# A two-layer gated cross-attention kernel: a new opening, row maxima spread by products instead of a transfer, and weight means taken by a product in a later stage

## The chip, the cores and the metric

The kernel runs on one core of a Trainium2 chip. The metric is the device time of one execution in microseconds (us), lower being better, as the median of several runs.

The core has five engines with one instruction stream each: PE (TensorE, the products), DVE (VectorE), ACT (ScalarE), POOL (GpSimd) and SP (SyncE, here only for transfers). They meet through semaphores alone. Products are written to PSUM, which has eight banks of 128 partitions x 512 words; all else lives in SBUF with 128 partitions. Transfers (DMA) are issued by SP, ACT or POOL and run beside the engines.

## What is computed

Eight sequences of 56 tokens (`x`, width 128, 448 tokens in all) look at eight contexts of 1500 rows (`ctx_1024`, width 128). Cut to what matters, the reference is

```python
x = x + tanh(g_xattn[0]) * L0_xattn(layernorm(x), ctx, ctx, ...)   # 16 heads of width 8
x = x + tanh(g_ffn[0])   * L0_ffn(layernorm(x), ...)               # 8 experts, the best one is taken
x = x + tanh(g_xattn[1]) * L1_xattn(ctx, ctx, layernorm(x), ...)   # one head of width 128
x = x + tanh(g_ffn[1])   * L1_ffn(layernorm(x), ...)               # ternary weights, conv over 3 tokens, silu

# L0_xattn: q = Q@Wq+bq, k = K@Wk+bk, v = V@Wv+bv, split in 16 heads
scores = einsum('bhqd,bhkd->bhqk', q, k) / sqrt(8)
out = softmax(scores) @ v                                # then @ Wo + bo

# L1_ffn, its weights: ternary, scaled by the mean of their absolute values
scale = 1.0 / clip(mean(abs(w)), 1e-5)
wq = clip(round(w * scale), -1, 1) / scale
```

## The kernel before, in words

**Stages.** In order: an opening (about 46 us), a loop over the eight contexts of the first attention (`body(b)` for b = 0 to 6 and `body_7`), the end of that attention, the eight experts, the second attention by four pairs of contexts, and the last feed-forward. PE has work in all of them, and each engine's program is one hand-written order; whatever is late on one engine stops the others at a semaphore.

**The first attention.** For context b the scores come as 12 tiles of 125 keys (`scores(b, t)`, L420 to L436): each is four products of 97 rows. The 97 rows are stacked: `k_st` holds for each group of four heads the rounded key (rows 0 to 31 and again 32 to 63), the rest that rounding left, `k_lo` (64 to 95), and a row of ones (96); `q_st` holds `q_hi`, `q_lo`, `q_hi` and, in row 96, minus the largest score of each of the 896 columns (16 heads x 56 tokens). Rounded by rest, this gives nearly full precision with fast products, and row 96 subtracts the maximum inside the product. ACT then takes the exponential (`probs`, L891), and `values` (L387) multiplies with the values.

**Copies.** `k_st` and `q_st` are filled by DMA from SBUF to SBUF, 12 copies of 32 partitions each for the keys (187.5 KB each, L271) and 12 for the queries (28 KB each, L280). SP issues all of them for context b + 1 during `body(b)`, then the load of a later context into `ctx_nat` (750 KB, L285), and last the row of maxima (L288). For context 0 POOL issues the 12 query copies (L1465).

**The row of maxima.** `row_chunks(b, ...)` (L438 to L452) makes, during context b, the 21 blocks of plain scores of context b + 1 (7 tiles of 128 query columns by 3 chunks of 500 keys), in two banks by turns. DVE reduces each block (`row_maxima`, L1140), then the three per tile (`negmax`, 128 x 7, L1145). PE transposes `negmax` to 7 x 128 (`transpose_maxima`, L457), ACT copies that to `negrow` (L869), and SP transfers it into row 96 of `q_st` (L288). `scores(b + 1, 0)` waits for it through the semaphore `q_stacked0` or `q_stacked1`. In front of those scores PE has only the last values of context b, two blocks for the next maxima and the transposes `T(b + 1, 0)`. `denominators` (L395) goes to the other of the two banks right behind the transpose.

**The opening.** SP loads `x`, the packed `early` weights (400 KB) and contexts 0 and 1 whole. DVE normalises the 448 tokens, PE transposes them, makes all queries in one product, then for context 0 all three transposed chunks (L369), all three key chunks (L361), and after that for context 1 the pieces T, V, K between the 21 blocks of context 0's maxima. DVE makes the rest `k_lo` of both contexts between its reductions (L1159). POOL makes the block-diagonal queries `qd_hi` and `qd_lo` (L1445).

**Experts.** Per expert PE has four up products and four down products, each in three parts, and one product that spreads the choice of expert with a weight whose step is 0 (`pick`, L651, once per expert). DVE and POOL split hiddens and weights. In the same stretch DVE takes the absolute sums of the two last weights (L1268) behind expert 0, POOL adds them over the partitions with `partition_all_reduce` (L1524) between its weights of expert 4, and DVE waits for that (`w_mean`) before it goes on to the hiddens of expert 2. DVE rounds the weights (`ternary`) behind experts 5 and 6.

## Time and profile before

| | us |
|---|---|
| median of 3 runs | 418.18 (415.97 to 420.46) |
| the profiled execution | 416.78 |
| its span, first to last instruction | 415.0 |
| PE busy in it | 335.6 (81%) |
| DVE busy | 234.6 (57%) |
| ACT busy | 212.0 (51%) |
| POOL busy | 106.3 (26%) |

The mean clock that TensorE was granted is 0.875 of the full 2.4 GHz. How to read it: a busy time is a sum over stages with different limits, and a PE at 81% can still be what ends each stage. What counts is where PE stands still, what ended that, and whether it goes on at the full or the half clock. Names in rows: "idle before <-releaser" in square brackets is the time for which the engine had nothing and what ended it; "issue" is a wait for which the profile has no releaser; PEld is the weight load; SPq, ACTq and POOLq rows are transfers being issued.

### The profile page before, as it was taken

How to read it: one execution, taken by the hardware profiler on the slowest of the kernel's cores; microseconds unless marked ns; L12 is line 12 of the kernel's file. 1: busy time of each engine (PE TensorE's matmuls, PEld its weight loads, DVE VectorE, ACT ScalarE, POOL GpSimd, SP SyncE). 2: the span in 40 equal slices, each digit the busy share in tenths (PEclk: the TensorE clock that was granted, in tenths of full speed). 3: DMA queues.
4: the chain of work that ended last, by engine and by line, in shares of the span. 5: the costliest groups of instructions: out<-in, count | busy, mean ns of one | idle time of the engine just before them, and what ended most of it. 6: DMA issues, size and time to landing. Idle time of an engine off the chain costs nothing.

```text
span 415.0 us, 7909 instructions
## 1 busy us (share of the span) xinstructions
PE 335.6 (81%) x3202; PEld 264.3 (64%) x3202; DVE 234.6 (57%) x452; ACT 212.0 (51%) x330; POOL 106.3 (26%) x119
## 2 busy tenths in 40 slices
PE   7794599798897997979969898489679968998235
PEld 6461586676786876758858677377558753567124
DVE  3495165266564565655646624758667951234695
ACT  1432266365664664646636556367636743444553
POOL 2840543413334224134210002603238010000000
PEclk9698599699899998998989999669968987999755
DMA  4395931992915718439166262330000000000000
GB/s 135 146 219 153 206 114 68 224 242 94 212 35 159 158 57 201 90 107 201 36 173 144 69 232 93 133 130 10 0 1 0 2 0 0 2 2 2 1 0 22
DMA packets 14452, 40.14 MB, mean 97 GB/s; under 512 B 3640, under 2 KB 7536, under 8 KB 14416
## 3 DMA queue, kind: packets, MB, share of 16 engines
q1 hardware_dynamic: 13072, 36.18, 32.5%
q0 software_dynamic: 1344, 3.46, 3.2%
q8 instruction: 25, 0.41, 0.4%
q14 instruction: 11, 0.09, 0.1%
HBM read 18.13 MB, written 0.23 MB: 44 GB/s over the span
## 4 chain that ended last, share of the span: by engine, by line
PE 60%; DVE 17%; issue 9%; ACT 7%; DMA 5%; POOL 2%; SPq 0%; DVEq 0%; ACTq 0%; POOLq 0%
PE banks L432 10%; PE bank L387 10%; PE bank L452 10%; PE bank L375 6%; DVE rowmax L1140 5%; PE banks L696 3%; ACT probs L891 2%; PE bank L491 2%; DMA ctx_nat<-ctx_in 2%; DMA q_st<-negrow 2%; PE bank L804 2%; DVE xn L1076 1%; PE banks L633 1%; PE bank L655 1%; PE banks L361 1%
## 5 line engine op out<-in xcount | busy, mean ns | idle before, releaser
L1140 DVE TENSOR_REDUCE rowmax<-bank 128x1 f32<-128x500 f32 x168 | 108.7, 675 | 71.4 <-PE bank L452 70.0
L891 ACT ACTIVATE probs<-banks 125x896 f32<-125x896 f32 x96 | 86.0, 916 | 65.8 <-PE banks L432 45.0
L432 PE MATMUL banks<-q_st,k_st 97*125 97x224 f32 x384 | 64.7, 301 | 26.7 <-issue 16.6
L432 PEld LDWEIGHTS banks<-q_st,k_st 97*125 97x125 f32 x384 | 58.4, 207 | 35.5 <-issue 28.2
L452 PE MATMUL bank<-k_hi,qd_hi 128*128 128x500 f32 x168 | 74.0, 477 | 3.4 <-DVE rowmax L1140 1.7
L387 PE MATMUL bank<-probs,v_aug 125*18 125x112 f32 x1536 | 41.5, 260 | 2.9 <-ACT probs L891 2.8
L387 PEld LDWEIGHTS bank<-probs,v_aug 125*18 125x18 f32 x1536 | 35.4, 98 | 12.1 <-ACT probs L891 9.6
L452 PEld LDWEIGHTS bank<-k_hi,qd_hi 128*128 128x128 f32 x168 | 32.2, 204 | 16.6 <-DVE rowmax L1140 12.0
L1478 POOL CAST k_hi<-k_f 128x500 fp32r<-128x500 f32 x18 | 10.8, 600 | 88.8 <-ACT k_f L880 88.8
L1504 POOL TENSOR_TENSOR w_lo<-w_sb,w_hi 128x512 fp32r<-128x512 f32 x16 | 22.1, 1396 | 33.1 <-DVE w_hi L1182 25.4
L375 PEld LDWEIGHTS bank<-early,ctx_T 128*125 128x125 f32 x168 | 26.9, 232 | 2.6 <-ACT v_aug L849 1.3
L375 PE MATMUL bank<-early,ctx_T 128*125 128x128 f32 x168 | 28.3, 324 | 0.0
L1224 DVE TENSOR_TENSOR h_lo<-h_f,h_hi 128x448 fp32r<-128x448 f32 x32 | 23.2, 741 | 5.9 <-ACT h_f L944 5.5
L1445 POOL TENSOR_TENSOR qd_hi<-q_hi,early 128x896 fp32r<-128x896 f32 x8 | 13.5, 1691 | 41.6 <-DMA q_st<-negrow 36.0
L944 ACT ACTIVATE h_f<-banks,late 128x448 f32<-128x448 f32 x32 | 20.2, 632 | 7.6 <-PE banks L635 4.6
L1480 POOL TENSOR_TENSOR k_lo<-k_f,k_hi 128x500 fp32r<-128x500 f32 x18 | 22.6, 1255 | 1.4
L941 ACT ACTIVATE h_hi<-banks,late 128x448 fp32r<-128x448 f32 x24 | 15.2, 635 | 13.2 <-PE banks L635 13.0
L849 ACT ACTIVATE v_aug<-bank 125x512 f32<-125x512 f32 x21 | 12.7, 603 | 16.2 <-PE bank L375 16.2
L1109 DVE RECIPROCAL recip<-bank 128x224 f32<-128x224 f32 x8 | 12.5, 1557 | 10.1 <-PE bank L395 10.1
L491 PE MATMUL bank<-ctx_T,early 128*128 128x500 f32 x36 | 18.2, 586 | 0.0
L1380 DVE TENSOR_REDUCE den<-banks 128x1 f32<-128x1500 f32 x4 | 6.9, 1721 | 19.2 <-PE banks L696 19.2
L840 ACT ACTIVATE ctx_T<-bank 128x500 f32<-128x500 f32 x18 | 10.5, 585 | 12.7 <-PE bank L369 12.7
(244 smaller groups left out, 533.6 us busy)
## 6 DMA issues: line engine op xcount, KB each, us to landing
k_st<-k_hi SPq DMA_DIRECT2D x64, 187.5 KB, 4.1
ctx_nat<-ctx_in SPq DMA_DIRECT2D x10, 750.0 KB
k_st<-k_lo SPq DMA_DIRECT2D x32, 187.5 KB, 4.1
ctx<-ctx_in SPq DMA_DIRECT2D x6, 750.0 KB
w_sb<-w_in POOLq DMA_DIRECT2D x1, 2048.0 KB, 14.9
q_st<-qd_hi SPq DMA_DIRECT2D x56, 28.0 KB
late<-late_in POOLq DMA_DIRECT2D x1, 861.5 KB, 5.3
q_st<-qd_lo SPq DMA_DIRECT2D x28, 28.0 KB
```

The lines of the kernel that those rows point to most:

```text
L375: last = mm(m[0:KT, D * i:D * i + D], ctx_T[:, n % 2, KT * t:KT * t + KT], ea("wv"), start=True, stop=True)
L387: last = mm(bank[OBANK][32 * j:32 * j + VW, at:at + VC], v_aug[0:KT, b % 2, t, g, :], probs[0:KT, (NT * b + t) % RING, VC * g:VC * g + VC] ...
L432: last = mm(bank[2 * (t % 2) + g // 2][0:KT, GC * (g % 2):GC * (g % 2) + GC], k_st[0:97, par, g, KT * t:KT * t + KT], q_st[0:97, par, GC * ...
L452: mm(bank[SBANK + u % 2][:, 0:CH], qd_hi[:, o, 128 * c:128 * c + 128], k_hi[:, o, CH * m:CH * m + CH], start=True, stop=True).then_inc(sem ...
L491: mm(bank[MBANK][:, 0:CH], ea("wk"), ctx_T[:, b % 2, CH * j:CH * j + CH], start=True, stop=True)\
L891: A(probs[0:KT, (NT * b + t) % RING, :].rearrange("p (a c) -> p a c", a=2), ps_all[0:KT, 2 * (t % 2):2 * (t % 2) + 2, 0:2 * GC], ACT.Exp). ...
L941: A(h_hi[:, n % (LAG + 1), :], bank[n % 4][:, 0:NTOK], ACT.Gelu, bias=b1).then_inc(sem("h_hi"), 1)
L944: A(h_f[:, n % 4, :], bank[n % 4][:, 0:NTOK], ACT.Gelu, bias=b1).then_inc(sem("gelu_done"), 1)
L1140: V.tensor_reduce(rowmax[:, u:u + 1], bank[SBANK + u % 2][:, 0:CH], AX.X, ALU.max)\
L1224: V.tensor_tensor(h_lo[:, n % (LAG + 1), :], h_f[:, n % 4, :], h_hi[:, n % (LAG + 1), :].bitcast(fp32), ALU.subtract)\
L1480: G.tensor_tensor(k_lo[:, par, at], k_f[:, par, at], k_hi[:, par, at].bitcast(fp32), ALU.subtract)\
L1504: G.tensor_tensor(lo[:, e % 3, :], w, hi[:, e % 3, :].bitcast(fp32), ALU.subtract).then_inc(sem(name), 1)
```

## The change

- **Opening.** Context 0 is loaded in three pieces of 250 KB, `early` in two parts by ACT (the first 203 KB hold what the first products need). The tokens are normalised, transposed and multiplied in two parts (112, then 336). Each chunk of context 0 goes through transposes and keys as it comes; the blocks of maxima begin as soon as the first keys are there, by key chunk first. `k_lo` of contexts 0 and 1 moves from DVE to POOL. The copies for context 0 are issued by three engines: SP those of `qd_hi` and `k_hi`, ACT those of `k_lo`, POOL those of `qd_lo`. The row of ones in `k_st` is written by DVE and POOL instead of a DMA.
- **Row of maxima.** `spread_maxima`: seven products whose weight is one column of `negmax` repeated 128 times and whose moving side is the identity; each gives 128 of the maxima in every partition. ACT copies 512 and DVE 384 of partition 96 straight into `q_st`. Transpose, `negrow` and transfer go. `denominators` moves behind `scores(b, 11)` and `K(b, 2)` and waits for DVE's copy.
- **Loads.** `late` goes one body later, its `woslot` part two bodies later, and the 2 MB of first expert weights as four pieces over four bodies instead of one transfer.
- **Weight means.** The absolute sums are taken in the second attention, added over the partitions by a product with `ones`, and the weights are rounded there, behind `pair_max(1)` and `pair_max(2)`.
- **A filler.** 26 products of 128 columns whose result nobody uses (`keep_warm`), ahead of the transposes for the experts' layernorm.

```diff
 # SP, opening
-            sp.dma_start(early[:, :], early_d).then_inc(sem("early_loaded"), 16)
-            for n in range(2):
-                sp.dma_start(ctx_nat[0:KT, n, :], ctx_v[n, :, :]).then_inc(sem(f"ctx_loaded{n}"), 16)
+            for j, name in enumerate(("ctx_first0", "ctx_first1", "ctx_loaded0")):
+                at = slice(TPC * D * j, TPC * D * (j + 1))
+                sp.dma_start(ctx_nat[0:KT, 0, at], ctx_v[0, :, at]).then_inc(sem(name), 16)
+            sp.dma_start(ctx_nat[0:KT, 1, :], ctx_v[1, :, :]).then_inc(sem("ctx_loaded1"), 16)
...
 # SP, every body
-                if rows:
-                    sp.wait_ge(sem("negrow_done"), b + 2)
-                    sp.dma_start(q_st[96:97, o, :].bitcast(fp32).rearrange("a (m c) -> a m c", m=RT),
-                                 negrow[:, :].bitcast(fp32)).then_inc(sem(f"q_stacked{o}"), 16)
...
 # PE
-            def transpose_maxima(b):
+            def spread_maxima(b):
                 pe.wait_ge(sem("max_done"), b + 2)
-                tp(bank[SBANK][0:RT, 0:128], negmax[:, :], ident).then_inc(sem("max_T"), 1)
+                for c in range(RT):
+                    ins = mm(bank[SBANK + c // 4][:, 128 * (c % 4):128 * (c % 4) + 128], negmax[:, c:c + 1].to_broadcast([128, 128]),
+                             ident_r[:, :], start=True, stop=True)
+                    if c == 3:
+                        ins.then_inc(sem("max_row_a"), 1)
+                ins.then_inc(sem("max_row_v"), 1)
...
-                transpose_maxima(b)
-                if b > 0:
-                    pe.wait_ge(sem("row_done"), SROWS * (b + 1) + SROWS - 1)
-                    denominators(b - 1, bank[5])
+                spread_maxima(b)
                 scores(b, 11)
                 K(b, 2)
+                if b > 0:
+                    pe.wait_ge(sem("row_placed_v"), b + 2)
+                    denominators(b - 1, bank[5])
...
+            pe.wait_ge(sem("att0_added"), 1)
+            keep_warm(26, bank[4])
             transpose_x("ln1")
...
 # ACT, then DVE
-                A(negrow[:, :], bank[SBANK][0:RT, 0:128], ACT.Copy).then_inc(sem("negrow_done"), 1)
+                A(q_st[96:97, (b + 1) % 2, 0:512], bank[SBANK][96:97, :], ACT.Copy).then_inc(sem("row_placed_a"), 1)
+                V.tensor_copy(q_st[96:97, (b + 1) % 2, 512:HQ], bank[SBANK + 1][96:97, 0:HQ - 512]).then_inc(sem("row_placed_v"), 1)
...
 # DVE, experts
             hidden_and_weights(0)
             mix(0)
-            for i, name in enumerate(("fw1", "fw2")):
-                V.tensor_reduce(wsc[:, i:i + 1], la(name), AX.X, ALU.add, apply_absolute_value=True)\
-                    .then_inc(sem("w_abs"), 1)
-            hidden_and_weights(1)
-            mix(1)
-            dve.wait_ge(sem("w_mean"), 1)
...
+            for e in range(1, E):
+                hidden_and_weights(e)
                 mix(e)
-                if e == 5:
-                    ternary(0, "fw1", fw1_q)
...
 # DVE, second attention
             pair_max(0)
+            weight_means()
             for p in range(NB // 2 - 1):
                 pair_max(p + 1)
+                if p == 0:
+                    ternary(0, "fw1", fw1_q)
+                if p == 1:
+                    ternary(1, "fw2", fw2_q)
                 pair_output(p)
...
 # POOL
+            G.memset(k_st[96:97, 0, 2:4, :].bitcast(fp32).rearrange("p g k -> p (g k)"), 1.0).then_inc(sem("k_ones_high"), 1)
...
-                if e == 4:
-
-                    pool.wait_ge(sem("w_abs"), 2)
-                    G.partition_all_reduce(wsc[:, 2:4], wsc[:, 0:2], 128, bass.bass_isa.ReduceOp.add).then_inc(sem("w_mean"), 1)
```

How PE's order moves in the opening. Before, from the filler on (L323 transposes tokens, L342 is the query product, L369 transposes context, L361 is a key product, L452 a block of maxima):

```order
L336 MATMUL banks<-ones 128x128 x13
L323 MATMUL bank<-early,xn 128x112 x4
L342 MATMUL bank<-x_T,early 128x448
L369 MATMUL banks<-early,ctx_nat 128x125 x12
L361 MATMUL banks<-ctx_T,early 128x500 x3
L452 MATMUL bank<-k_hi,qd_hi 128x500 x2
L369 MATMUL banks<-early,ctx_nat 128x125 x4
```

And in the changed kernel (L356 transposes tokens, L350 is the query product, L365 transposes context, L360 is a key product, L457 a block of maxima):

```order
L344 MATMUL banks<-ones 128x128 x13
L356 MATMUL bank<-early,xn 128x112
L365 MATMUL banks<-early,ctx_nat 128x125 x4
L350 MATMUL bank<-x_T,early 128x112
L365 MATMUL banks<-early,ctx_nat 128x125 x4
L360 MATMUL banks<-ctx_T,early 128x500
L365 MATMUL banks<-early,ctx_nat 128x125 x4
L360 MATMUL banks<-ctx_T,early 128x500
L457 MATMUL bank<-k_hi,qd_hi 128x500 x2
L360 MATMUL banks<-ctx_T,early 128x500
```

The first block of maxima now stands behind two of the three key products and one of the four token transposes; the other three transposes and the second query product (336 columns) come between the 4th and the 5th block.

How PE's order moves at the end of a body (here of `body(1)`). Before (L387 is `values`, L457 the transpose of the maxima, L395 the denominators, L432 scores, L491 a key product):

```order
L387 MATMUL bank<-probs,v_aug 18x112 x32
L457 MATMUL bank<-early,negmax 7x128
L395 MATMUL bank<-o_cur,early 128x224
L432 MATMUL banks<-q_st,k_st 125x224 x4
L491 MATMUL bank<-ctx_T,early 128x500
```

And in the changed kernel, the same place (L384 `values`, L466 the seven spreading products, L436 scores, L360 a key product, L392 the denominators):

```order
L384 MATMUL bank<-probs,v_aug 18x112 x32
L466 MATMUL bank<-ident_r,negmax 128x128 x7
L436 MATMUL banks<-q_st,k_st 125x224 x4
L360 MATMUL bank<-ctx_T,early 128x500
L392 MATMUL bank<-o_cur,early 128x224
```

Seven products stand where one transpose stood, and the denominators moved behind the scores and the key product.

How POOL's order moves at the start. Before (ISA is an instruction of POOL's own program; L1425 and L1427 make the inverse root of the variances, L1445 the diagonal queries):

```order
L1430 MEMSET woslot 128x512
L1431 MEMSET magic 128x1
L1425 ISA
L1425 TENSOR_SCALAR rstd<-meanvar 112x4
L1427 TENSOR_TENSOR rstd<-rstd,minus_half 112x4
```

And in the changed kernel (L1508 and L1510 make the inverse root, L1536 the diagonal queries, L1543 the rest of the keys):

```order
L1513 MEMSET woslot 128x512
L1514 MEMSET magic 128x1
L1517 MEMSET k_st 1x3000
L1508 ISA
L1508 TENSOR_SCALAR rstd<-meanvar 112x1
L1510 TENSOR_TENSOR rstd<-rstd,minus_half 112x1
L1508 TENSOR_SCALAR rstd<-meanvar 112x3
L1510 TENSOR_TENSOR rstd<-rstd,minus_half 112x3
L1536 TENSOR_TENSOR qd_hi<-q_hi,early 128x896
L1536 TENSOR_TENSOR qd_lo<-q_lo,early 128x896
L1543 TENSOR_TENSOR k_lo<-k_f,k_hi 128x500 x3
```

A fill of 3000 words in one partition now stands ahead of the ISA row, and three key rests behind the diagonal queries.

## Rows read from the trace of the kernel before

**Rows 1.** The page's groups: line engine op, out<-in, xcount | busy, mean ns | idle before, releaser.
```profile
L1445 POOL TENSOR_TENSOR qd_hi<-q_hi,early 128x896 fp32r<-128x896 f32 x8 | 13.5, 1691 | 41.6 <-DMA q_st<-negrow 36.0
```

**Rows 2.** The chain in order of time: start us, us, what.
```profile
71.73 3.97 issue
...
102.18 2.62 issue
...
129.75 2.35 issue
...
211.22 3.06 issue
```

**Rows 3.** Timeline of the opening: start us, us, engine, line, op, out<-in, count, [idle<-releaser].
```profile
1.15 5.91 PE L336 MATMUL banks<-ones 128*128 128x128 f32 x26 [1.15 <-POOL ones L1429]
...
11.61 2.76 PE L369 MATMUL banks<-early,ctx_nat 125*128 125x125 f32 x12 [1.56 <-DMA ctx_nat<-ctx_in]
...
17.90 1.01 PE L452 MATMUL bank<-k_hi,qd_hi 128*128 128x500 f32 x2
...
35.87 0.17 DVE L1145 TENSOR_REDUCE negmax<-rowmax 128x7 f32<-128x21 f32 x1
...
46.32 1.15 PE L432 MATMUL banks<-q_st,k_st 97*125 97x224 f32 x4 [8.43 <-DMA q_st<-negrow]
```

**Rows 4.** Windows: stretch, length, busy PE, PEld, DVE, ACT, POOL, clock, DMA share, GB/s.
```profile
12.00:14.00 2.00, 2.00 (x12) 2.00 (x11) 0.00 (x0) 1.01 (x2) 1.92 (x2) 0.50 0.32 135
70.65:82.00 11.35, 7.38 (x33) 6.70 (x33) 3.70 (x7) 3.49 (x5) 5.12 (x4) 0.71 0.87 204
128.67:139.60 10.93, 8.49 (x48) 7.42 (x48) 6.18 (x10) 5.79 (x8) 4.16 (x3) 0.84 0.87 206
270.34:277.00 6.66, 6.03 (x22) 5.32 (x23) 2.78 (x9) 3.77 (x6) 0.00 (x0) 0.51 0.32 130
```

**Rows 5.** Timeline of SP: transfers as they are issued, around the end of a body.
```profile
65.97 0.48 SPq L285 DMA_DIRECT2D ctx_nat<-ctx_in  x1
67.81 0.77 SPq L288 DMA_DIRECT2D q_st<-negrow  x1
...
102.01 1.58 SPq L271 DMA_DIRECT2D k_st<-k_hi  x2
...
119.93 0.59 SPq L280 DMA_DIRECT2D q_st<-qd_lo  x1
```

**Rows 6.** Timeline of POOL and DVE in the opening.
```profile
1.03 0.53 POOL L1430 MEMSET woslot<- 128x512 f32 x1
...
5.17 0.22 POOL L1425 TENSOR_SCALAR rstd<-meanvar 112x4 f32<-112x4 f32 x1 [3.58 <-DVE meanvar L1070]
...
31.56 1.25 DVE L1140 TENSOR_REDUCE rowmax<-bank 128x1 f32<-128x500 f32 x2
...
35.23 0.73 DVE L1159 SCALAR_TENSOR_TENSOR k_lo<-banks,early,k_hi 128x500 fp32r<-128x500 f32 x1
```

**Rows 7.** Timeline of PE: a value piece at the full clock.
```profile
27.72 1.04 PE L375 MATMUL banks<-early,ctx_T 128*125 128x128 f32 x8
```

**Rows 8.** Timeline of the experts: PE's product with a weight of step 0, and POOL.
```profile
293.17 0.47 PE L651 MATMUL bank<-chosen_T,pick 8*128 8x448 f32 x1
...
315.41 0.46 PE L651 MATMUL bank<-chosen_T,pick 8*128 8x448 f32 x1
...
320.88 0.47 PE L651 MATMUL bank<-chosen_T,pick 8*128 8x448 f32 x1
```
**Rows 9.** Timeline of POOL in the experts.
```profile
299.26 0.41 POOL L1524 PARTITION_ALL_REDUCE wsc<-wsc  x1 [5.96 <-issue]
...
307.64 2.86 POOL L1504 TENSOR_TENSOR w_lo<-w_sb,w_hi 128x512 fp32r<-128x512 f32 x2 [7.41 <-issue]
```

**Rows 10.** Timeline: ahead of the experts, and DVE's first maximum of the second attention.
```profile
270.34 1.01 PE L323 MATMUL bank<-early,xn 112*128 112x112 f32 x4 [4.63 <-DVE xn L1076]
...
348.92 1.72 DVE L1380 TENSOR_REDUCE den<-banks 128x1 f32<-128x1500 f32 x1 [8.77 <-PE banks L696]
```

More of the change, by code:

```diff
@@ L182, in flamingo_kernel, with row_block @@
         w2_v = w2_d.rearrange("e (c p) d -> p e c d", p=128)
[L187 to L188 removed]
         SROWS = RT * NCH
[L191 to L195 removed]
+        OPENING = [("T", 1, 0, 2), ("T", 1, 1, 3), ("T", 1, 2, 0), ("K", 1, 0, 1), ("K", 1, 1, 2), ("K", 1, 2, 3),
+                   ("V", 0, 0, 0), ("V", 0, 1, 1), ("V", 0, 2, 2)]
         def k_part(part, n, j):
[L200 to L202 removed]
+            if part == "hi":
+                return (sem("k_hi_first"), j + 1) if n == 0 else (sem("k_hi_done"), NCH * (n - 1) + j + 1)
+            return sem("k_lo_done"), NCH * n + j + 1
+        def row_block(b, u):
+            return (u % RT, u // RT) if b < 0 else (u // NCH, u % NCH)
         def at_work(b):
@@ L225, in q_count @@
         def q_count(b):
-            return 16 * 13 * (b // 2 + 1) - (0 if b % 2 else 16 * 12)
+            return 16 * 12 * (b // 2 + 1) - (0 if b % 2 else 16 * 12)
         def act_rounds(n):
@@ L317, in _, with keep_warm @@
             mm, tp = nc.tensor.matmul, nc.tensor.transpose
+            def keep_warm(n, m):
+                for _ in range(n):
+                    mm(m[:, 0:128], ones[:, :], ones[:, :], start=True, stop=True)
             def transpose_x(name):
@@ L511, in body @@
                 row_chunks(b, 0, 2)
-                T(b, 0)
+                if b > 0:
+                    T(b, 0)
+                else:
+                    Vp(b, 0)
                 scores(b, 0)
@@ L516, in body @@
                 row_chunks(b, 3, 4)
-                Vp(b, 0)
+                if b > 0:
+                    Vp(b, 0)
+                else:
+                    T(b, 0)
                 row_chunks(b, 4, 5)
@@ L575, in body_7 @@
                 values(b, 8, 12)
-            queries()
-            first_steps()
+            opening()
             for b in range(NB - 1):
@@ L892, in exponentials @@
                       ps_all[0:KT, 2 * (t % 2):2 * (t % 2) + 2, 0:2 * GC], ACT.Exp).then_inc(sem("exp_done"), 1)
-            queries()
-            first_steps()
+            opening()
             for b in range(NB):
-                T(b, 0)
+                if b > 0:
+                    T(b, 0)
+                else:
+                    Vp(b, 0)
                 exponentials(b, 0, 2)
-                Vp(b, 0)
+                if b > 0:
+                    Vp(b, 0)
+                else:
+                    T(b, 0)
                 exponentials(b, 2, 4)
@@ new lines, in key_low, with key_parts @@
+            def key_low(n, j):
+                at = slice(CH * j, CH * j + CH)
+                pool.wait_ge(sem("k_f_done"), NCH * n + j + 1)
+                pool.wait_ge(*k_part("hi", n, j))
+                G.tensor_tensor(k_lo[:, n % 2, at], k_f[:, n % 2, at], k_hi[:, n % 2, at].bitcast(fp32), ALU.subtract)\
+                    .then_inc(sem("k_lo_done"), 1)
+            def key_parts(n):
+                b = n - 2
+                for j in range(NCH):
+                    at = slice(CH * j, CH * j + CH)
+                    pool.wait_ge(sem("k_f_done"), NCH * n + j + 1)
+                    if j == 0 and b >= 0:
+                        pool.wait_ge(sem(f"k_stacked{b % 2}"), 16 * 12 * (b // 2 + 1))
+                        pool.wait_ge(sem("row_mm"), SROWS * (b + 1))
+                    G.tensor_copy(k_hi[:, n % 2, at], k_f[:, n % 2, at]).then_inc(sem("k_hi_done"), 1)
+                    key_low(n, j)
```

393 lines of the change are left out of this document (228 added, 165 removed).

## The prediction

> **What bounds the kernel now.** I read the page first: PE is busy 81% of the span, DVE 57%, so PE's idle time and its clock are what there is to win. Among the costly groups one stands out, POOL waiting 36.0 us in all for a transfer of 3.5 KB, the row of maxima `q_st<-negrow` [rows 1]. Then the chain of waits in order of time, to see what that transfer does to the end: "issue", time in which PE stood still and no releaser is named, ends at the first scores of a context six times, 3.97, 2.62, 2.35 (three like it, 2.2 to 2.4) and 3.06 us [rows 2]. Then the timeline of the opening: the first scores start at 46.32 after 8.43 us of waiting for the row of maxima, though the last maximum was ready at 35.87 + 0.17 [rows 3]. So the row of maxima, 3.5 KB, costs 10 us there. Windows tell the rest. After each of those waits PE goes on at the half clock: the stretch from 70.65 to 82 has a mean grant of 0.71, that from 128.67 to 139.6 0.84, with all DMA engines busy (0.87, some 205 GB/s), while a context load alone uses a share of 0.32 at 135 GB/s [rows 4]. SP's timeline names the culprit of the waits: the 750 KB load of a context is issued at 65.97, the row of maxima behind it at 67.81, and the scores start at 75.7. The row queues behind the load [rows 5].
>
> **The opening.** Before, the first block of maxima came at 17.90 and the last maximum at 36.04, 18.1 us later [rows 3]. PE can't transpose before its filler ends at 1.15 + 5.91 = 7.06. The context's transposes began at 11.61, released by the load; a third of it needs 256 KB at 135 GB/s = 1.9 us, so it should be there about 4 us earlier, before PE is free. What decides is then the first 112 tokens. POOL now fills 3000 words of one partition first: 512 took 0.53, so 3.1 us, to about 4.8. Then comes its ISA row and the inverse root. Before, this ISA row lay inside a gap of 3.58 us that DVE's variances ended, so it costs between 0 and 3.6 [rows 6]. That puts the tokens at PE between 7.1 and 10; I take 8.6. From there to the first block my walk through the order has transposes and ACT's copies (1.2), the query product (0.3), DVE's three short steps (1.0), POOL's `qd_hi` (1.7 [rows 1]) and hand-overs (0.7), 4.9 in all, with the key chunks beside it: 13.5, bounds 12 to 15.
>
> The 21 blocks cost DVE 0.63 to 0.68 each, 14.2 at most. Three of the six `k_lo` of 0.73 lay inside the old stretch and three ahead of the first maximum [rows 6]; all go to POOL. Against that, the last key product and the second query part with its waits on ACT come in between, and PE's pieces between pairs of blocks remain. From below 14.2, from above 18.9 (my walk with every wait in it); I take 17.5, so the last maximum at 31.0. Then seven spreading products (0.9), a copy (0.6, as other steps of 512 columns), two blocks and a value piece (1.04 [rows 7]) and the scores: 34.5. Bounds 29.4 and 37.5. Gain 46.3 - 34.5 = **11.8**. The copies for context 0 are 2.25 MB, 11 us at 205 GB/s; SP can start at about 16, so they land near 28, under cover of the maxima. Without the wait PE doesn't start `body(0)` at the half clock, about 2 us; gain **2.0** (0 to 2.4).
>
> **The ends of bodies.** The six waits go: 3.97 + 2.62 + 3 x 2.35 + 3.06 = **16.7**. Behind PE at this point nothing else is late: keys and queries were stacked during the body, the context is loaded long before. What comes late next is `exp(11)`, as before. The half clock goes too: a grant of 0.71 over 11.35 us is 6.6 us at the half clock, 0.84 over 10.93 is 3.5; half of each is work that would be quicker, 3.3 + 5 x 1.75 = 12.0. DVE's blocks limit part of that stretch, so I take 0.7 of it, **8.4** (0 to 12).
>
> The spreading costs in every body. One single-pass product of 128 columns is not in the trace; a product of 128 columns in two passes costs 1.04 / 4 = 0.26 [rows 7], and the product with a step-0 weight 0.47 for 448 columns [rows 8]. From below 0.05 each, from above 0.26. I take 0.15: 7 x 0.15 = 1.05 less the transpose's 0.28, about 0.8 with the copies' effect, times 7 = **-5.6** (0 to -11). ACT copies 512 instead of 128 columns, 0.35 more, beside `scores(b, 11)`. The denominators come 1.7 us later; DVE's reciprocal (1.56) then ends about when `values(8..12)` does, so block 1 of the next body waits at most 0.3.
>
> **The experts.** From one step-0 product to the next an expert takes 320.88 - 315.41 = 5.47 us when nothing is late; from 293.17 to 315.41 two experts took 22.24 [rows 8]. In there POOL stood still for 5.96 us ahead of `partition_all_reduce` and for 7.41 ahead of the next `w_lo`, with nothing to wait for [rows 9]; DVE waited on the sum and PE on both, and PE then ran at the half clock. All of it goes: 22.24 - 10.94 = **11.3**. At least the first hold (about half) is sure. The Trainium skill (GPSIMD Engine Reference, 2.1 Instruction dispatch) says that the first call of a freshly loaded POOL routine pays about 6 us for loading its code; the 5.96 agrees, and by this rule both holds vanish, as in my sum.
>
> The two rounded weights and their sums are eight DVE steps on 512 columns, about 0.6 each (a maximum over 500 costs that [rows 6]), two to four of them per pair of contexts, in a stage where DVE has one maximum of 1.72 and little else per pair [rows 10]; PE gets one short product, and a pair's maximum and exponentials stand between it and the values that wait for its answer: **-0.3**. If that cover were gone, 5. The filler: PE is free at 270.34 - 4.63 = 265.7 and was wanted at 270.34 [rows 10]. 13 such products took 5.91 [rows 3], so 26 take 11.8 at the half clock and, by 0.23 each at the full one, 6.0. I take 7.5 (three us at the half clock, then full): 2.9 late. In return the 6.66 us behind it, at 0.51 of the clock [rows 4], shrink by up to 3.0. Net **0**, bounds -4.5 to +1.4. The spread loads I count at nothing: nobody waited for them, and their pieces lie beside the bodies.
>
> **Sum.** 11.8 + 2.0 + 16.7 + 8.4 - 5.6 + 11.3 - 0.3 = 44.3. Against the profiled execution, 416.8 - 44.3 = 372.5; the median of the runs is 1.4 above that execution, so 374.
>
> **Rivals.**
> - *Copies become the bound.* Per body SP issues 12 key and 12 query copies, from 102.01 to 120.5, 18.5 us [rows 5]; with landing about 22 us from a start 0.4 ahead of the body, in bodies of 24.5 instead of 27.3 (the distance of two scores' starts, 104.80 to 132.10 [rows 2]). The margin is 2 us, and four bodies get 0.5 MB of expert weights on top (2.5 us at 205 GB/s). If it is used up, each of 6 bodies waits 1 to 2 us and cools again: +6 to +15, so 385. The Trainium skill (DMA: Bandwidth & Descriptors, Issuing engines are not separate DMA queues) says that transfers issued by different engines run on the same 16 DMA engines and save issue time alone. Here the share of 0.87 during the copies agrees. By it the three queues of the opening save issuing only. For: shares of 0.87. Against: no copy was waited for before. 15%.
> - *POOL's code is paid in the open.* If the ISA row at the start costs what the row ahead of `partition_all_reduce` shows, 5.96, the tokens come at 4.8 + 6.0 + 1 = 11.8 instead of 8.6: +3.2, so 377, inside my range. The Trainium skill's page named above (GPSIMD) gives the same 6 us. Against it stands the gap of 3.58. 15%.
> - *The clock doesn't come back.* Short waits are left at every end (for `exp(11)`) and in the opening; if they suffice to halve the clock, the 8.4 and 2.0 stay away and the filler costs 4.5: +15, so 389. Against it: at the full clock the other waits inside a body were of that size too, and the half clock came behind the long one. 8%.
> - *Slower than before.* The seven products read one column 128 times, and two copies and POOL's 6000-word fill touch one partition. If a spreading product cost 0.9 us or more, each body would lose 7 x 0.9 = 6.3, with the opening 50 us, and the gain is gone: 420 or more. It decides from 0.9 per product; the 0.47 of a step-0 weight with 448 columns [rows 8] speaks against it. 2%.
> - *The change doesn't do what it says*, because the wait at the scores is not the row's but the query copies': then only the opening and experts gain, about 22, so 396. Against it: in SP's order the query copies stand ahead of the load, the row alone behind it [rows 5]. 3%.
>
> My own course has 57%. Range 360 to 389: down to where the opening reaches its lower bound (5), the clock gives all 12 (3.6) and the spreading is cheap (4); up through the first three rivals. Runs of this kernel lie within about 1% of each other, so 1% is what can be told from no change. Faster by over 1%: 0.96; within 1%: 0.02; slower by over 1%: 0.02.
>
> **What would show it.** Right: first scores at about 34.5; the row of maxima absent from the chain; a first product of each body's scores with no "issue" ahead of it; bodies of 24 to 24.5 us with a clock near 1.0; step-0 products 5.5 us apart for all experts; spreading products of 0.1 to 0.2 each. Wrong: scores that wait on a DMA of `q_st` or `k_st`, a half clock behind the body ends, first maxima later than 15, or experts with a POOL gap left.

## The result, and the profile after

| | before | after |
|---|---|---|
| median, us | 417.1 (4 runs beside those of after) | 376.63 (375.97 to 377.49, 4 runs) |
| after / before | | 0.902, 95% interval 0.896 to 0.908 |
| profiled execution, its span | 416.8, 415.0 | 377.5, 375.7 |
| PE busy | 335.6 (81%) | 324.5 (86%) |
| mean granted clock | 0.875 | 0.945 |

374.0 was forecast, 360 to 389 as range. The page of the changed kernel, first the busy times, then the chain by engine, then the costliest groups:

```profile
PE 324.5 (86%) x3306; PEld 256.5 (68%) x3306; DVE 248.8 (66%) x459; ACT 215.6 (57%) x334; POOL 122.8 (33%) x126
...
PE 57%; DVE 25%; ACT 8%; issue 6%; DMA 2%; ACTq 1%; POOL 1%; SPq 0%; DVEq 0%
...
L1228 DVE TENSOR_REDUCE rowmax<-bank 128x1 f32<-128x500 f32 x168 | 108.5, 675 | 38.5 <-PE bank L457 37.1
...
L457 PE MATMUL bank<-k_hi,qd_hi 128*128 128x500 f32 x168 | 70.7, 458 | 10.0 <-DVE rowmax L1228 8.1
```

No group waits for the row of maxima any more [rows 1], and PE waits for DVE instead, 8.1 us. PE's waits, as us in total, times, longest, show that 4.9 of these are one wait:

```profile
PE bank L457 <- DVE rowmax L1228: 8.1, 7, 4.9
...
PE bank L705 <- DVE chosen_y L1327: 2.3, 3, 0.9
...
PE banks L365 <- DMA ctx_nat<-ctx_in: 1.4, 2, 0.8
```

The timeline shows where it lies. This is the start of `body(0)` on POOL, DVE and PE:

```profile
31.66 5.10 POOL L1588 MEMSET k_st<- 1x6000 f32 x1
...
32.04 0.57 DVE L1185 TENSOR_SCALAR q_f<-bank,early 128x336 f32<-128x336 f32 x1
32.64 4.30 DVE L1186 CAST q_hi<-q_f 128x336 fp32r<-128x336 f32 x1
36.98 0.51 DVE L1187 TENSOR_TENSOR q_lo<-q_f,q_hi 128x336 fp32r<-128x336 f32 x1
...
30.41 1.00 PE L466 MATMUL bank<-ident_r,negmax 128*128 128x128 f32 x7
...
33.19 0.67 PE L436 MATMUL banks<-q_st,k_st 97*125 97x224 f32 x4
38.75 0.76 PE L457 MATMUL bank<-k_hi,qd_hi 128*128 128x500 f32 x1 [4.88 <-DVE rowmax L1228]
```

DVE's rounding of 336 columns takes 4.30 us and ends with POOL's fill of one partition (31.66 + 5.10 = 36.76). The reductions stand behind it on DVE, and PE stands at the next block. The windows tell what follows (columns as in [rows 4]):

```profile
38.80:50.00 11.20, 11.09 (x77) 9.44 (x81) 7.43 (x12) 6.17 (x8) 4.13 (x4) 0.77 0.79 162
...
61.00:85.00 24.00, 23.74 (x321) 19.77 (x324) 14.82 (x25) 16.52 (x24) 9.94 (x10) 1.00 0.69 170
...
133.00:157.00 24.00, 23.39 (x312) 19.48 (x311) 17.14 (x26) 15.74 (x23) 9.69 (x9) 1.00 0.72 165
```

Behind the wait PE goes on at a mean grant of 0.77. From `body(1)` to `body(5)` it has all of the clock and is busy 97 to 99% of the time; the stretches at 0.71 and 0.84 [rows 4] are gone.

Where the 39.3 us of the span went, by marks that both timelines have (first scores of contexts 0, 1, 7; first product with the step-0 weight; the sum of the tokens behind the experts, `x_tok` on DVE), in us:

| stretch | before | after | gain | forecast |
|---|---|---|---|---|
| start to first scores | 46.32 | 33.19 | 13.1 | 11.8 |
| `body(0)` | 29.38 | 30.56 | -1.2 | 7.5 |
| `body(1)` to `body(6)` | 161.02 | 143.08 | 17.9 | 14.0 |
| `body_7` to first step-0 product | 45.50 | 43.82 | 1.7 | 0 |
| experts | 52.83 | 43.73 | 9.1 | 11.3 |
| second attention to the end | 79.95 | 81.32 | -1.4 | -0.3 |

The forecasts of the bodies are the terms 2.0, 16.7, 8.4 and -5.6, laid to their bodies: 2.0 + 3.97 + 0.7 x 3.3 - 0.8 = 7.5 for `body(0)`, the rest for the others.

### The profile page after: what moved, and what is told of

Its sections match the earlier page's. It is cut to its first block, busy times and chain, and to the rows that moved or that the text cites. A ratio compares the mean times of both kernels' runs of the same rounds, so it can differ in the third digit from the quotient of the medians.

```text
span 375.7 us, 8185 instructions
## 1 busy us (share of the span) xinstructions
PE 324.5 (86%) x3306; PEld 256.5 (68%) x3306; DVE 248.8 (66%) x459; ACT 215.6 (57%) x334; POOL 122.8 (33%) x126
## 4 chain that ended last, share of the span: by engine, by line
PE 57%; DVE 25%; ACT 8%; issue 6%; DMA 2%; ACTq 1%; POOL 1%; SPq 0%; DVEq 0%
PE bank L457 9%; PE bank L384 8%; PE banks L436 8%; DVE rowmax L1228 6%; PE bank L371 5%; PE bank L360 4%; PE banks L746 4%; DVE recip L1196 3%; DMA ctx_nat<-ctx_in 2%; PE bank L861 2%; DVE h_lo L1307 2%; PE bank L466 2%; PE bank L325 2%; ACT probs L970 1%; DVE o_all L1198 1%
## 5 line engine op out<-in xcount | busy, mean ns | idle before, releaser
L457 PE MATMUL bank<-k_hi,qd_hi 128*128 128x500 f32 x168 | 70.7, 458 | 10.0 <-DVE rowmax L1228 8.1
L436 PE MATMUL banks<-q_st,k_st 97*125 97x224 f32 x384 | 60.4, 288 | 1.6 <-ACT probs L970 1.4
L436 PEld LDWEIGHTS banks<-q_st,k_st 97*125 97x125 f32 x384 | 53.5, 193 | 8.3 <-ACT probs L970 4.3
L457 PEld LDWEIGHTS bank<-k_hi,qd_hi 128*128 128x128 f32 x168 | 30.3, 193 | 24.1 <-issue 13.6
L384 PE MATMUL bank<-probs,v_aug 125*18 125x112 f32 x1536 | 41.5, 260 | 1.3 <-ACT probs L970 1.3
L384 PEld LDWEIGHTS bank<-probs,v_aug 125*18 125x18 f32 x1536 | 35.4, 98 | 8.1 <-ACT probs L970 5.0
L1554 POOL CAST k_hi<-k_f 128x500 fp32r<-128x500 f32 x21 | 12.6, 600 | 84.8 <-ACT k_f L899 84.8
L1543 POOL TENSOR_TENSOR k_lo<-k_f,k_hi 128x500 fp32r<-128x500 f32 x24 | 30.0, 1251 | 4.1 <-ACT k_f L899 1.0
L1307 DVE TENSOR_TENSOR h_lo<-h_f,h_hi 128x448 fp32r<-128x448 f32 x32 | 28.1, 895 | 3.0 <-ACT h_f L1028 2.5
L371 PEld LDWEIGHTS bank<-early,ctx_T 128*125 128x125 f32 x168 | 21.0, 187 | 2.3 <-ACT v_aug L916 1.3
L371 PE MATMUL bank<-early,ctx_T 128*125 128x128 f32 x168 | 22.2, 274 | 0.0
L1508 POOL TENSOR_SCALAR rstd<-meanvar 112x4 f32<-112x4 f32 (+3 forms) x6 | 1.4, 234 | 54.6 <-DVE meanvar L1154 54.6
L916 ACT ACTIVATE v_aug<-bank 125x512 f32<-125x512 f32 x21 | 12.7, 602 | 11.4 <-PE bank L371 11.4
L360 PE MATMUL bank<-ctx_T,early 128*128 128x500 f32 x36 | 18.1, 585 | 0.0
L1458 DVE TENSOR_REDUCE den<-banks 128x1 f32<-128x1500 f32 x4 | 6.9, 1722 | 16.6 <-PE banks L746 16.6
L907 ACT ACTIVATE ctx_T<-bank 128x500 f32<-128x500 f32 x18 | 10.6, 588 | 12.4 <-PE bank L365 12.4
```

The costliest lines, as they stand in the source:

```text
L360: mm(m[:, 0:CH], ea("wk"), ctx_T[:, n % 2, CH * j:CH * j + CH], start=True, stop=True).then_inc(sem("k_mm"), 1)
L371: last = mm(m[0:KT, D * i:D * i + D], ctx_T[:, n % 2, KT * t:KT * t + KT], ea("wv"), start=True, stop=True)
L384: last = mm(bank[OBANK][32 * j:32 * j + VW, at:at + VC], v_aug[0:KT, b % 2, t, g, :], probs[0:KT, (NT * b + t) % RING, VC * g:VC * g + VC] ...
L436: last = mm(bank[2 * (t % 2) + g // 2][0:KT, GC * (g % 2):GC * (g % 2) + GC], k_st[0:97, par, g, KT * t:KT * t + KT], q_st[0:97, par, GC * ...
L457: mm(bank[SBANK + u % 2][:, 0:CH], qd_hi[:, o, 128 * c:128 * c + 128], k_hi[:, o, CH * m:CH * m + CH], start=True, stop=True).then_inc(sem ...
L1307: V.tensor_tensor(h_lo[:, n % (LAG + 1), :], h_f[:, n % 4, :], h_hi[:, n % (LAG + 1), :].bitcast(fp32), ALU.subtract)\
```

## The experiments

All are edits of the changed kernel, but for e9 and e10, which start from e2's. Times are medians; the ratios are to the kernel before on the same chip, where it ran at 418.0 (e1 to e4), 418.7 (e5 to e8) and 420.2 (e9 to e12). The changed kernel's ratio is 0.902. A ratio's interval is about 1% to either side, so for effects under 4 us the distances in the timelines carry the verdict.

Two stretches differ between profiles without any edit in them, and small gains are to be held against that. The opening and `body(0)` of the kernels that leave them alone (the changed one, e5, e7, e8, e11) reach the first scores of context 1 at 62.5 to 64.4. From the first scores of context 7 to the first step-0 product the kernels with the filler take 43.8 to 46.2 us: the clock falls there in some profiles and not in others (0.50 from 210 to 214 in e9, 0.70 from 230 to 234 in e1, 1.00 throughout in the changed kernel). The bodies between agree within 0.1 us.

**e1: the fill at another place.**

```diff
-            pool.wait_ge(*k_part("lo", 1, NCH - 1))
-            G.memset(k_st[96:97, 1, :, :]...
             for b in range(NB - 2):
                 diagonal(b + 2, 0)
                 diagonal(b + 2, 1)
+                if b == 0:
+                    pool.wait_ge(sem("qd_done"), 3)
+                    G.memset(k_st[96:97, 1, :, :]...
```

> The changed kernel, with POOL's fill of 6000 words (the row of ones for odd contexts) moved behind the diagonal queries of context 2, into a stretch where POOL stood idle for 6.8 us and DVE only reduces maxima out of PSUM. Nothing is left out. Theory (the fill holds DVE): DVE's rounding of 336 query columns takes 0.2 to 0.4 us instead of 4.30, the first block of body(0) starts 4 us earlier, PE keeps the full clock: 5 to 7 us faster than the changed kernel, 370 to 372 us, and DVE's reductions beside the moved fill keep their 0.63 each. Rival (the rounding waits for something else that is due at 36.8, such as a transfer): it still ends at about 36.8 and the time stays at 376 to 377.

372.72 us (369.85 to 377.75), ratio 0.894 (0.884 to 0.904). DVE, POOL and PE in its timeline (the profiled execution is the longest of the four, so its span is not compared):

```profile
32.87 0.34 DVE L1186 CAST q_hi<-q_f 128x336 fp32r<-128x336 f32 x1
...
37.38 5.10 POOL L1592 MEMSET k_st<- 1x6000 f32 x1
...
41.09 0.68 DVE L1228 TENSOR_REDUCE rowmax<-bank 128x1 f32<-128x500 f32 x1 [0.58 <-PE bank L457]
...
38.27 1.10 PE L365 MATMUL bank<-early,ctx_nat 125*128 125x125 f32 x4 [2.14 <-DMA ctx_nat<-ctx_in]
```

The rounding takes 0.34, and a reduction beside the same fill, 41.09, keeps its 0.68: the fill held the cast. The gain by the medians, 3.9 us, is below the 5 to 7 expected, and the full clock that was expected did not come in this profile: PE now meets the load of context 2, which the old wait had hidden, waits 2.14 us for it, and is granted 0.50 from 38 to 42. Its `body(0)` takes 62.36 - 33.41 = 28.95 us, only 1.6 less than in the changed kernel.

**e2: the same fill, another source for the rounding.**

```diff
-                link(V.tensor_copy(q_hi[:, at], q_f[:, at]))
+                link(V.tensor_scalar(q_hi[:, at], bank[m][:, ...], ea("bq"), ..., ALU.add, ALU.mult))   # part 1 only
```

> The changed kernel, the fill where it is; only DVE's rounding of the second query part reads the product in PSUM (same bias and scale) instead of q_f in SBUF. Nothing is left out. The Trainium skill (SBUF - State Buffer, section on who contends) says that a DVE copy or cast between SBUF and SBUF takes a port pair that GpSimd holds for a whole instruction, and that a subtraction of two SBUF operands contends only with a GpSimd operation that reads. Theory (port): the rounding takes about 0.4 to 0.6 us beside the 5.1 us fill, q_lo keeps its 0.5, and the time falls by about 4 to 6 us to 371 to 373, though POOL's diagonal queries still come behind the fill. Rival (the fill slows whatever DVE does beside it): it takes over 2 us and the time stays above 375.

371.66 us, ratio 0.896 (0.886 to 0.906).

```profile
31.09 5.10 POOL L1591 MEMSET k_st<- 1x6000 f32 x1
...
32.08 0.57 DVE L1189 TENSOR_SCALAR q_hi<-bank,early 128x336 fp32r<-128x336 f32 x1
32.69 0.51 DVE L1190 TENSOR_TENSOR q_lo<-q_f,q_hi 128x336 fp32r<-128x336 f32 x1
...
36.61 0.65 PE L365 MATMUL bank<-early,ctx_nat 125*128 125x125 f32 x4 [1.03 <-DMA ctx_nat<-ctx_in]
...
58.28 0.67 PE L436 MATMUL banks<-q_st,k_st 97*125 97x224 f32 x4
```

The fill lies beside all of it and holds none of DVE's steps: 0.57 from PSUM against 4.30 from SBUF. `body(0)` takes 58.28 - 32.63 = 25.65 us instead of 30.56, at a clock of 1.00 (the wait for the load is 1.03 here, not 2.14 as in e1), and the span is 5.4 us shorter, as expected. This agrees with the Trainium skill (SBUF — State Buffer, Who interferes with whom): a cast between SBUF and SBUF can take a port pair that a GpSimd instruction holds to its end, and a subtraction of two SBUF operands is not held by one that only writes; q_lo's 0.51 is the second half of that.

**e3: SP issues the k_lo copies.** The four `act.dma_start(k_st[64:96, ...])` move to SP, behind those of `k_hi`.

> The changed kernel, with the four copies of k_lo for context 0 issued by SP behind those of k_hi instead of by ACT, ahead of the loads of contexts 2 and 3. Nothing is left out. In the changed kernel ACT stood 4.99 us at these four issues. Theory: ACT's evacuation of the second transposed chunk of context 1 comes 3 to 4 us earlier, but the 21 reductions of DVE set the pace there, so that the first scores move from 33.2 to 32 to 33: 0.3 to 1.5 us faster. Rival: SP issues them too late for the first scores, which wait for k_st: slower by up to 3 us.

379.86 us, ratio 0.914 (0.905 to 0.923): slower by about 3 us, the rival's size but not its cause. The first scores came 0.8 us earlier, at 32.39, and did not wait. PE waited later, and `body(0)` takes 66.09 - 32.39 = 33.7 us instead of 30.56:

```profile
23.12 3.33 SPq L294 DMA_DIRECT2D k_st<-k_lo  x4
26.50 1.68 SPq L298 DMA_DIRECT2D ctx_nat<-ctx_in  x2
...
42.65 1.09 PE L369 MATMUL bank<-early,ctx_nat 125*128 125x125 f32 x4 [4.31 <-DMA ctx_nat<-ctx_in]
```

The load of context 2 is issued at 26.50 instead of 23.66, behind the added copies, and PE waits 4.31 us for it. The 4.99 us that ACT spends on these four issues avoid that.

**e4: the row of maxima by transfer again.** One transpose, `negrow`, SP's DMA behind the load, as in the old code; the spread products and both copies go.

> The changed kernel with the row of maxima back by transfer: one transpose of negmax, ACT's copy to negrow, SP's DMA behind the context load; the denominators stay at their new place. Nothing is left out. Forecast from the terms of the prediction (16.7 + 8.4 - 5.6 for the bodies, and the wait of the opening, 8 us with its clock, 2): 27 to 30 us slower than the changed kernel, 403 to 407 us, with waits of 2 to 4 us ahead of each scores(b, 0) and PE at the half clock behind them. Rival (the spread loads had already taken the collision away, or the waits come from the query copies): under 10 us slower.

407.99 us, ratio 0.982 (0.972 to 0.993): 31.4 us slower than the changed kernel. PE's waits (in all, times, longest), then the first scores of contexts 0 and 2, then a window:

```profile
PE banks L444 <- DMA q_st<-negrow: 38.3, 7, 16.4
```

```profile
49.29 1.15 PE L444 MATMUL banks<-q_st,k_st 97*125 97x224 f32 x4 [16.40 <-DMA q_st<-negrow]
...
106.92 1.15 PE L444 MATMUL banks<-q_st,k_st 97*125 97x224 f32 x4 [6.94 <-DMA q_st<-negrow]
```

```profile
49.29:61.30 12.01, 11.90 (x73) 10.24 (x77) 6.86 (x11) 7.14 (x9) 1.82 (x2) 0.74 0.17 52
```

This is 1 us above the forecast, and it falls in other places: up to the first scores of context 7 the profiled execution (34 us longer in all) loses 16.1 us in the opening, where 10 were expected, and 17.6 in the bodies, where the terms made 19.5. Without the spread row the new opening gives nothing: its first scores come at 49.29 against 46.32 before; the row is issued at 31.25 behind two context loads and lands 17.9 us later. So this part is worth more than all the rest together in the new order of loads; in the old order the opening's wait was 8.43 [rows 3].

That the load in front is what holds the row was argued from SP's order, and no run put the row first. One row of e4 speaks for it: that of context 7, the only one with no load ahead, is issued at 237.77, and its scores start at 240.54 without a wait, while the six behind a load took 5.4 to 10.8 us to land. The DMA engines were also less busy there (0.16), so load and queue are not told apart.

**e5: no filler.** `keep_warm(26, ...)` taken out.

> The changed kernel without the 26 filler products ahead of the transposes for the experts' layernorm; nothing that the output needs is left out. In the changed kernel these products take 5.97 us, all at the full clock, and end when the tokens are ready. Theory (the filler costs nothing and keeps the clock): PE stands still for 6 us and goes on at the half clock for some 6 us, as before: 2 to 4 us slower than the changed kernel, 379 to 380. The prediction's term (worth 0, bounds -4.5 to +1.4 for the filler): 376 to 377.

378.30 us, ratio 0.909 (0.898 to 0.921), 1.7 us above the changed kernel, which is within the interval. One window of e5, the same of the changed kernel, then the filler in the changed kernel's timeline:

```profile
240.50:250.60 10.10, 9.69 (x37) 8.00 (x38) 5.91 (x15) 8.09 (x14) 0.00 (x0) 0.70 0.28 116
```

```profile
240.50:250.60 10.10, 8.80 (x45) 6.72 (x45) 6.32 (x16) 8.06 (x14) 0.00 (x0) 1.00 0.32 130
```

```profile
234.48 5.97 PE L325 MATMUL bank<-ones 128*128 128x128 f32 x52
240.49 0.60 PE L331 MATMUL bank<-early,xn 112*128 112x112 f32 x4
```

From the transposes to the first step-0 product it is 251.53 - 239.29 = 12.2 us without and 250.65 - 240.49 = 10.2 with the filler: 2.1 us, the low end of the theory. The filler delays nothing: the transposes start 33.7 us behind the first scores of context 7 in both. But it doesn't always keep the clock. In the profiles of e2 and e10, which have it, the same stretch takes 11.4 us at a grant of 0.85; in the others that have it 10.1 to 10.2 (10.6 in e8, whose edit falls into it). Why is open.

**e6: the spreading twice.** The loop over the seven columns runs two times.

> The changed kernel with all seven spreading products made twice in every body and in the opening, ACT and DVE both waiting for the last one. Nothing is left out. Theory (0.14 us per product, on the path that ends each body): 8 x 7 x 0.14 = 7.8 us, and up to 0.4 per body for ACT's later start: 7 to 11 us slower, 384 to 388. Rival (the spreading is hidden behind other waits): under 3 us slower.

382.90 us, ratio 0.918 (0.907 to 0.930). One body's end:

```profile
82.19 1.78 PE L466 MATMUL bank<-ident_r,negmax 128*128 128x128 f32 x14
```

Seven more products lengthen the row by 0.78 us (1.78 against 1.00), and a body by 0.9 (from the last scores of one to those of the next, 109.05 - 83.80 = 25.25 against 107.38 - 83.03 = 24.35), 0.13 per product with all that hangs on it. Six such bodies are the 5.3 us by which `scores(7, 0)` starts later (212.15 instead of 206.83). The medians differ by 6.3, less than the 7 to 11 expected, because `body(0)` did not get longer: the first scores come 0.96 later, but the last scores of context 0 at 59.39 against 59.53.

**e7: the weight means in the experts.** `partition_all_reduce`, DVE's sums and roundings go back to their old places.

> The changed kernel with the weight means back in the experts: absolute sums behind expert 0, partition_all_reduce on POOL between its weights of expert 4, rounding behind experts 5 and 6. Nothing is left out. Forecast from the prediction's term: POOL stands still for about 6 and about 7 us around that operation, 11 us slower by the term of 11.3, 386 to 389. What the trace of the changed kernel suggests: 3 us less, since there DVE makes the later experts 6.2 to 6.7 us long instead of 5.47, which a POOL that comes late would undo: 7 to 9 us slower, 383 to 386. Rival (only the first hold is real): 4 to 6 us slower. The second attention should be shorter by 0 to 1.5 us without the means in it.

384.50 us, ratio 0.925 (0.917 to 0.933): 7.9 us slower. POOL and PE:

```profile
267.92 0.41 POOL L1626 PARTITION_ALL_REDUCE wsc<-wsc  x1 [5.55 <-issue]
...
275.84 2.86 POOL L1607 TENSOR_TENSOR w_lo<-w_sb,w_hi 128x512 fp32r<-128x512 f32 x2 [6.95 <-issue]
...
262.24 0.47 PE L701 MATMUL bank<-chosen_T,pick 8*128 8x448 f32 x1
...
284.48 0.47 PE L701 MATMUL bank<-chosen_T,pick 8*128 8x448 f32 x1
289.96 0.47 PE L701 MATMUL bank<-chosen_T,pick 8*128 8x448 f32 x1
```

Both holds are back, and two experts take 22.24 us, to the hundredth what [rows 8] show. So the means' own price is the 11.3 of the prediction. But the experts as a whole are only 48.0 - 39.65 = 8.3 us longer (first to last step-0 product), because the later ones run at 5.47 again.

**e8: ACT rounds every hidden.** `act_rounds(n)` returns True.

> The changed kernel with ACT making the rounded hidden h_hi for all four chunks of an expert instead of three; DVE loses one cast of 0.8 us per expert. Nothing is left out. Theory (DVE, slowed by POOL's reads of the same time, ends the experts 4 to 7): step-0 products come 5.5 to 6.0 us apart for all experts, 1 to 3 us faster, 373.5 to 375.5. Rival (ACT, busy 4.5 us of an expert, becomes late, or POOL's own weights are what PE waits for): 376 us or more.

373.96 us, ratio 0.898 (0.890 to 0.907). The six distances between the first seven step-0 products are 5.47 (in the changed kernel the last three were 6.20, 6.69, 6.68), and first to last takes 36.5 instead of 39.6 us: 3.1 of the stretch, 2.7 of the median.

**e9: the load of context 2 first.** On e2's kernel.

```diff
+            sp.wait_ge(sem("t_done"), NCH)
+            sp.dma_start(ctx_nat[0:KT, 0, :], ctx_v[2, :, :]).then_inc(sem("ctx_loaded0"), 16)
             sp.wait_ge(sem("qd_hi_done"), 1)
...
```

> The kernel of e2 (rounding from PSUM), and SP issues the load of context 2 ahead of the copies of qd_hi and k_hi for context 0, as soon as context 0 is transposed (11.7 us), instead of behind them (23.3 us). Nothing is left out. In e2 the first transposes of context 2 waited until 36.61 for this load, and e1's until 38.27. Theory (with the rounding free, this load is what body(0) waits for, late because SP issues it late): no wait on ctx_nat in body(0), scores of context 0 still at 32 to 34, 1 to 3 us faster than e2, 369 to 371. Rival (the load takes the DMA engines from the k_hi copies, which then end the opening): scores later by 1 to 4 us with a wait on k_st, 372 to 375.

376.61 us, ratio 0.911 (0.906 to 0.917): the rival came true, 5 us slower than e2.

```profile
17.23 8.77 SPq L292 DMA_DIRECT2D k_st<-k_hi  x8
...
37.97 1.15 PE L437 MATMUL banks<-q_st,k_st 97*125 97x224 f32 x4 [4.21 <-DMA k_st<-k_hi]
```

The load is off the path, and the copies of `k_hi` are on it: their issue takes 8.77 instead of 7.00 us, and the last one lands 13.2 us after its issue. In either order something is late; the order decides what.

**e10: e9 and e8 together.**

> The kernel of e9 and in the experts ACT makes all four rounded hiddens, as in e8. Nothing is left out. If the three causes are independent their gains add: e2 5.0 (less in the ratio), e8 2.7, and the load's 1 to 3, together 366 to 369. Rival: the gains share one wait, and it stays at e9's time.

374.16 us, ratio 0.906 (0.902 to 0.909), 2.5 us under e9 and 5 above the forecast of 366 to 369: e8's gain stands, e9's loss too. The fastest kernels that ran are thus e1 and e2. e2 with e8's edit would by these numbers come to about 369 us (371.66 - 2.7); it was not run.

**e11: less reading by POOL.** For experts 3 to 7 POOL makes the rest of the second weight in one column only, which leaves that part of the computation out; POOL's other steps stay.

> The changed kernel; POOL's subtraction for the rest of the second expert weight is made on 1 column instead of 512 for experts 3 to 7, so that part of the computation is left out (those products read an older rest). POOL's casts and the subtractions for the first weight stay. Theory (DVE's h_lo takes 1.6 us instead of 0.62 where POOL reads beside it, and that makes DVE the bound): fewer of DVE's h_lo are long, its waits ahead of the down products vanish, step-0 products come 5.47 to 5.6 us apart from the fourth on (6.2, 6.7, 6.7 in the changed kernel), 2 to 3.5 us faster, 373 to 375. Rival (DVE's own number of steps is the bound, POOL beside it plays no part): intervals of 6.7 stay.

373.67 us (2 runs), ratio 0.904 (0.900 to 0.908). The six distances are 5.47 here too. DVE and POOL of e11, then of the changed kernel:

```profile
270.70 1.45 DVE L1307 TENSOR_TENSOR h_lo<-h_f,h_hi 128x448 fp32r<-128x448 f32 x1 [0.18 <-ACT h_f L1028]
...
272.90 0.63 DVE L1307 TENSOR_TENSOR h_lo<-h_f,h_hi 128x448 fp32r<-128x448 f32 x1
...
270.13 1.54 POOL L1615 TENSOR_TENSOR w_lo<-w_sb,w_hi 128x512 fp32r<-128x512 f32 x1 [2.95 <-DVE w_hi L1265]
```

```profile
275.03 1.59 DVE L1307 TENSOR_TENSOR h_lo<-h_f,h_hi 128x448 fp32r<-128x448 f32 x1
...
274.83 1.31 POOL L1614 TENSOR_TENSOR w_lo<-w_sb,w_hi 128x512 fp32r<-128x512 f32 x1
```

The subtraction at 275.03 lies beside POOL's and takes 1.59; with POOL's gone, its counterpart at 272.90 takes 0.63, while the one at 270.70, which still has POOL's first subtraction beside it, takes 1.45. e8 and e11 reach the same 5.47 by two ways, less work for DVE and less beside it.

**e12: the loads together again.**

> The changed kernel with the load of late and its woslot part back in body(0) and all 2 MB of first expert weights issued in body(1). Nothing is left out. The prediction counted their spreading at nothing: 376 to 377. Rival (the copies of the next context, all DMA engines busy, are delayed past the end of their body): 2 MB at some 205 GB/s are 10 us of transfer in one body whose copies have 2 us to spare, so a wait on k_st or q_st ahead of scores(2, 0) or on the next context's load: 3 to 9 us slower, 380 to 386.

381.26 us (376.62 to 383.04), ratio 0.915 (0.898 to 0.933), an interval that reaches down to no difference. The trace decides: there is a wait ahead of `scores(2, 0)` that the changed kernel hasn't, and the clock is lower behind it. A row of the timeline and a window (the changed kernel has 1.00 from 85 to 109):

```profile
89.21 0.67 PE L436 MATMUL banks<-q_st,k_st 97*125 97x224 f32 x4 [2.08 <-issue]
```

```profile
85.00:97.00 12.00, 9.82 (x91) 8.39 (x84) 8.31 (x13) 5.93 (x8) 4.99 (x4) 0.86 0.84 176
```

`body(1)` and `body(2)` together take 114.44 - 63.23 = 51.2 us against 111.74 - 63.75 = 48.0, and `scores(7, 0)` starts at 209.56, 2.7 us later. The rival holds at the lower end of its size. The profile names no releaser for the wait; that it is the copies fits the DMA share of 1.04 from 78 to 82, where the changed kernel has 0.46.

## Why the prediction was right, and where its terms were not

The course was right and the sum 5 us too high (44.3 against 39.3 of the span). Part of that closeness is luck: by the table's rows the forecast was some 7 us too low in three of them and 12 too high in the other three. The time itself was missed by only 2.6, because 1.4 us were added for the runs' median above the profiled execution, and after the change the median lies 0.9 below it. Term by term:

- *The row of maxima* was the cause of the waits; e4 shows it by giving them back. The waits and their clock (16.7 and 8.4) are gone. The 0.7 of the half clock was too careful: `body(1)` to `body(6)` gained 17.9 against 14.0 forecast, and with all of the half clock the forecast would be 16.6. The spreading was sized well: 0.9 per context for seven products (e6), where the prediction took 1.05.
- *The opening*, 11.8 forecast, 13.1 measured. The first tokens reached PE at 7.04 instead of 8.6, and so the first block came at 11.94 instead of 13.5, since POOL's first rows cost nothing: in

```profile
1.72 2.59 POOL L1517 MEMSET k_st<- 1x3000 f32 x1
...
5.62 0.22 POOL L1508 TENSOR_SCALAR rstd<-meanvar 112x1 f32<-112x1 f32 x1 [1.32 <-DVE meanvar L1154]
...
11.94 1.00 PE L457 MATMUL bank<-k_hi,qd_hi 128*128 128x500 f32 x2
...
30.18 0.17 DVE L1233 TENSOR_REDUCE negmax<-rowmax 128x7 fp32r<-128x21 f32 x1
```

  the ISA row ahead of 5.62 hides behind DVE's variances, as the gap of 3.58 [rows 6] suggested; the rival that POOL's code is paid in the open is refuted. The last maximum was there 30.35 - 11.94 = 18.4 us behind the first block, 17.5 were taken.
- *`body(0)`* is the term that failed: 7.5 forecast, -1.2 measured. The prediction saw the fill of 6000 words only as something that touches one partition, and gave it no price of its own and no neighbour. It priced the 3000 words well (3.1 estimated, 2.59 measured), so its length was known; what was missing was the question which of DVE's steps lies beside it. e1 and e2 show that the fill held one cast, and e2 that this, with the half clock behind the wait, cost 4.9 us of this body (30.56 against 25.65). The remaining 3.8 us have two causes in view, and their sizes stay open: in e1 and e2 PE meets the load of context 2, which SP issues at about 23 behind the copies (1 to 2 us, and the clock in e1), and the half clock of the old start, put at 2.0, was an estimate.
- *The experts*, 11.3 forecast, 9.1 measured. The term itself was exact (e7: 22.24 - 10.94). The sign given for it, 5.5 us for all experts, was wrong for the last three: with POOL no longer held up, its reads come beside DVE's subtractions in every expert, DVE becomes the bound and adds 0.7 to 1.2 us per expert, 3.1 in all (e8, e11). Behind the last step-0 product 0.8 came back (4.85 us to `x_tok` before, 4.08 after).
- *The filler*, 0 forecast, 2.1 measured in one pair of profiles (e5) and 1.7 in the stretch, less than this stretch differs between profiles. It ran at the full clock from its first product, in 5.97 us instead of 7.5, and was over when the tokens were ready.
- *The spread loads*, nothing forecast, 3 us by e12. In the old kernel nobody waited for these loads; in the shorter bodies somebody would, had they stayed together. A term of nothing was read from bodies of 27.3 us and not checked against 24.4.
- *The second attention*, -0.3 forecast, -1.4 in this profile. The scores of the second pair ran mostly at the half clock there, as the chain in order of time shows (start, us, what):

```profile
303.38 4.37 PE banks L746 x12
...
313.12 4.36 PE banks L746 x12
322.27 2.52 PE banks L746 x12
```

  In e1's profile the second of these rows is 4.36 too; before and in all others it is 2.67. From `x_tok` to the end e7, without the means there, takes 79.9 us, and the kernels with them 80.0 to 81.3. So the means cost 0.1 to 1.4 there, and what sets the clock of that one stretch stays open.
- *Copies become the bound* was given 15%. It did not happen in the changed kernel, but e12 brings it about in `body(1)`, and e3 and e9 make a load or a copy late in the opening, each by a small shift. The rule of the Trainium skill given there (DMA: Bandwidth & Descriptors, Issuing engines are not separate DMA queues) agrees with e3: with the four copies in another queue the DMA engines moved no more, 202 GB/s from 20 to 33 us against 207 in the changed kernel, and only what was late changed.

## What to carry to other kernels

When a small transfer sits behind a big one in a queue, making the small thing by compute can be worth its products: here 0.9 us per context against 3 us of wait and a half clock. When a wait of that size goes, list for each engine what runs beside the critical steps that move together, POOL's fills and reads beside DVE's casts and two-operand steps above all; then redo each "hidden" load against the shorter stage. A row whose duration is over ten times that of its twin (4.30 against 0.34) and which ends with a neighbour's row names a suspect; it took e1 and e2 to make it the cause.

## What the runs showed of the hardware that was not expected

- A DVE cast from SBUF to SBUF that starts beside a POOL fill of a single partition waits for the end of the fill (4.30 us against 0.34); the same rounding with its input in PSUM (0.57), a two-operand subtraction (0.51) and reductions from PSUM (0.68) beside the same fill don't.
- A DVE subtraction of two SBUF operands takes 1.45 to 1.6 us instead of 0.62 beside a POOL subtraction that reads SBUF (e11 and the changed kernel).
- A fill of one partition is paid by its length: 3000 words 2.59 us on POOL, 2.56 on DVE, 6000 words 5.10. A fill of 512 words in all 128 partitions took POOL 0.53 [rows 6].
- Four DMA issues on ACT's queue held ACT for 4.99 us while the DMA engines were busy, 1.2 us each, against 0.8 each on SP later in the same stretch (e3).
